# Unread TensorE products in the waits of a Mamba and mixture-of-experts block, and convolution taps in two parts

**Trace summary.** How to read it: one execution, slowest core, us unless ns; L and a number is a source line. 1 busy time by engine, 2 the same in 40 slices (tenths; PEclk the granted TensorE clock), 3 DMA queues, 4 the chain that set the end, 5 groups by cost and what they waited for, 6 DMA issues and landing times.

```text
span 201.5 us, 3851 instructions
## 1 busy us (share of the span) xinstructions
PE 158.1 (78%) x1302; PEld 114.2 (57%) x1302; DVE 141.4 (70%) x414; ACT 119.9 (60%) x275; POOL 106.3 (53%) x110
## 2 busy tenths in 40 slices
PE   0667599499589899979999997630385899899794
PEld 0443363344154476559997684200345899789794
DVE  3599949979989649894599996869588255242083
ACT  2277889989998994371558998812432352553200
POOL 5584999926923000194779996000477774563400
PEclk9996579759999999985699999995559699999999
DMA  5969910000000000000114323500015359615746
GB/s 160 341 199 257 259 59 0 0 3 0 0 0 0 0 5 2 0 5 0 67 57 174 121 104 125 192 0 0 13 52 159 92 138 256 169 19 166 255 172 250
DMA packets 15075, 19.49 MB, mean 97 GB/s; under 512 B 2512, under 2 KB 9936, under 8 KB 15056
## 3 DMA queue, kind: packets, MB, share of 16 engines
q1 hardware_dynamic: 13968, 17.94, 27.3%
q0 software_dynamic: 1088, 1.31, 3.2%
HBM read 12.69 MB, written 6.55 MB: 96 GB/s over the span
## 4 chain that ended last, share of the span: by engine, by line
PE 52%; ACT 20%; issue 12%; POOL 7%; DMA 5%; DVE 3%; SPq 1%; POOLq 0%; DVEq 0%; ACTq 0%
PE bank L979 10%; PE bank L1077 8%; PE bank L1096 6%; PE bank L869 6%; ACT xn L539 6%; ACT xhat L539 5%; PE bank L965 4%; POOL gate_z L496 4%; PE bank L1061 3%; ACT conv L637 3%; DMA y<-in_w_mod 2%; PE bank L897 2%; DMA gate_z<-norm_rows,slot_row 2%; PE bank L884 2%; PE bank L951 2%
## 5 line engine op out<-in xcount | busy, mean ns | idle before, releaser
L1175 DVE SCALAR_TENSOR_TENSOR conv<-u,vec,conv 128x1024 f32<-128x1024 f32 x24 | 38.2, 1600 | 5.4 <-ACT conv L637 4.9
L412 POOL TENSOR_TENSOR rstd<-var,minus_half 128x8 f32<-128x8 f32 (+1 forms) x16 | 21.3, 1331 | 20.8 <-DVE var L1160 14.0
L496 POOL DMA_INDIRECT gate_z<-norm_rows,slot_row x16 | 16.8, 1049 | 22.5 <-DVE slot_row L1367 17.9
L979 PE MATMUL bank<-wout_g,y 128*128 128x128 f32 x128 | 19.7, 318 | 0.4 <-DVE y L1291 0.4
L869 PE MATMUL bank<-xn_t,win_t 128*128 128x512 f32 x32 | 19.0, 708 | 1.0 <-ACT xn_t L564 1.0
L979 PEld LDWEIGHTS bank<-wout_g,y 128*128 128x128 f32 x128 | 18.2, 226 | 2.0 <-DVE y L1291 0.7
L539 ACT ACTIVATE xhat<-hs,neg_shift,rstd 128x128 f32<-128x128 f32 x28 | 11.5, 482 | 10.7 <-POOL neg_shift L414 10.7
L1077 PE MATMUL bank<-gate_z,conv 128*128 128x128 bf16 x288 | 16.6, 219 | 1.6 <-issue 1.6
L1096 PE MATMUL bank<-gate_z,experts 128*128 128x128 f32 x128 | 17.0, 287 | 0.9 <-issue 0.9
L1077 PEld LDWEIGHTS bank<-gate_z,conv 128*128 128x128 bf16 x288 | 16.1, 98 | 2.1 <-issue 2.1
L1096 PEld LDWEIGHTS bank<-gate_z,experts 128*128 128x128 f32 x128 | 15.8, 201 | 1.8 <-issue 1.8
(11 more groups left out here) (209 smaller groups left out, 357.9 us busy)
## 6 DMA issues: line engine op xcount, KB each, us to landing
experts<-in_w SPq DMA_DIRECT2D x48, 128.0 KB, 3.0
norm_rows<-xhat SPq DMA_DIRECT2D x8, 256.0 KB, 2.1
sum_rows<-hs SPq DMA_DIRECT2D x8, 256.0 KB, 2.2
hs<-sum_rows SPq DMA_DIRECT2D x8, 256.0 KB, 5.1
out<-hs SPq DMA_DIRECT2D x7, 256.0 KB, 2.1
xs<-in_x SPq DMA_DIRECT2D x3, 512.0 KB, 6.8
xs<-in_x SPq DMA_DIRECT2D x2, 256.0 KB, 3.4
y<-in_w_mod SPq DMA_DIRECT2D x1, 384.0 KB, 4.6
```

Source lines behind the costliest of these rows:

```text
L412: ins = pool.tensor_tensor(r, var[:, kind, b, j0:j0 + n], minus_half[:, 0:n], ALU.pow)
L496: pool.indirect_dma_start(out=picked[:, t // B, t % B, :], out_offset=None, in_=norm_rows, in_offset=bass.IndirectOffsetOnAxis(ap=slot_row ...
L979: ins = pe.matmul(out_bank[k1 % 2][:, k * D:(k + 1) * D], y_pair[:, k1 % 2, k // 2, m, (k % 2) * CH:(k % 2 + 1) * CH], wout_g[:, b, m, :], ...
L1175: dve.scalar_tensor_tensor(out=acc, in0=u[:, m, HALO - s:HALO - s + STEPS, :], scalar=conv_w[:, CONV_TAPS * (m + 1) - 1 - s:CONV_TAPS * (m ...
```

**Starting point.**

| what | before |
|---|---|
| median of 3 runs | 205.55 us |
| profiled execution: its own time, its span | 203.25 us, 201.5 us |
| busy: TensorE, VectorE, ScalarE, GpSimd | 158.1, 141.4, 119.9, 106.3 us |
| granted TensorE clock, mean of the execution | 0.89 |
| chain that ended last, by engine | TensorE 52%, ScalarE 20%, issue 12%, GpSimd 7%, DMA 5%, VectorE 3% |
| granted clock in 15 to 20, 20 to 25, 25 to 30 us | 0.70, 0.50, 0.77 |
| in 35 to 40, 40 to 45 us | 0.75, 0.57 |
| in 85 to 90, 90 to 95, 95 to 100 us | 0.87, 0.50, 0.61 |
| in 135 to 140, 140 to 145, 145 to 150, 155 to 160 us | 0.65, 0.50, 0.50, 0.70 |
| ScalarE busy in the 10 us from 30 us | 10.00 us |
| VectorE busy in the 10 us from 30 us, in the 20 us from 100 us | 9.86 us, 19.29 us |

**Computes.**

```python
sa, ca, ga, sb, cb, gb = (silu(c) @ wmod) split in six      # ga, gb held at |g| >= 0.25
h = layernorm(x) * (1 + ca) + sa
x = x + ga * mixer(h)
h = layernorm(x) * (1 + cb) + sb
x = x + gb * experts(h)

def mixer(x):                                   # D_INNER 256, D_STATE 16, D_CONV 4
    u, z = split(layernorm(x, gamma, beta) @ W_in.T)
    xc = silu(causal_depthwise_conv(u, conv_w, 4 taps) + conv_b)
    state = state @ A.T + u_t @ Bm.T            # scan over the 1024 tokens
    out = (xc + state @ Cm) * sigmoid(z)
    return x + out @ W_out.T

def experts(h):                                 # E 16, DFF 256, capacity 32 per batch
    probs = softmax over tokens of silu(h @ r1) @ r2
    weights, tokens = top_k(probs, 32), weights divided by their sum
    out_e = (silu(h[tokens] @ w1) * (h[tokens] @ w2)) @ w3
    return scatter-add of out_e * weights to the tokens
```

**Change tried.** Unread products (`unread`, in a helper `keep_busy` that makes one for each size given) are added to TensorE's stream at waits: between the power products and behind them at the start, ahead of the transposes of batches 0 to 2, behind the scan, between the first two units, behind the logits and in the waits of top-k, between the first transposes of gathered rows (there in place of two smaller ones), and ahead of the second group's transposes. The halo of `u` and ScalarE's copy that filled it are gone, and each tap is two VectorE instructions: one for the steps whose source is in the same chunk, one for the first s steps, whose source is in the chunk before. The last tap of the last batch is moved from ahead of the units to behind the second unit's gate products. ScalarE runs the second norm of batch 0 ahead of the copy of `into_pad`.

```diff
--- before.py
+++ after.py
@@ -136,8 +136,7 @@
         xn = sb("xn", [P, STEPS, D])
         xn_t = sb("xn_t", [P, 2, STEPS, CH])
 
-        HALO = CONV_TAPS - 1
-        u = sb("u", [P, M, HALO + STEPS, CH])
+        u = sb("u", [P, M, STEPS, CH])
         conv = sb("conv", [P, M, B, STEPS * CH])
         gate_z = sb("gate_z", [P, M, B, STEPS * CH])
         y = sb("y", [P, 2, M, W])
@@ -424,7 +423,6 @@
             pool.affine_select(out=select_last[:, :], in_=select_last[:, :], compare_op=ALU.not_equal,
                                fill=1.0, base=PAD, pattern=[[-1, P]], channel_multiplier=1
                                ).then_inc(const_ready, 1)
-            pool.memset(u[:, :, 0:HALO, 0:1], 0.0).then_inc(const_ready, 1)
             pool.memset(carry2[:, :, 0:1], 0.0).then_inc(const_ready, 1)
             pool.memset(carry1[:, :, 0:1], 0.0).then_inc(const_ready, 1)
 
@@ -613,10 +611,9 @@
             first_norm(1, 1)
             act.wait_ge(pow_mm, 4)
             act.activation(bin_w[:, :], small_bank[0:S, 0:D], ACT.Copy).then_inc(pow_ready, 1)
+            second_norm(0)
             act.wait_ge(pow_mm, 5)
             act.activation(into_pad[:, PAD:], small_bank[:, 0:P], ACT.Copy).then_inc(pow_ready, 1)
-
-            second_norm(0)
             transposed(0)
             for b in range(B):
                 n = 8 * b
@@ -625,15 +622,11 @@
 
                         n += 1
                         act.wait_ge(xz_mm, n)
-                        if b == 0:
-                            act.wait_ge(const_ready, 8)
-                        else:
+                        if b > 0:
                             act.wait_ge(conv_done, 2 * (b - 1) + m + 1)
                         src = xz_bank[(n - 1) % 4]
                         tiles = src[:, :].rearrange("p (j c) -> p j c", c=CH)
-                        act.activation(u[:, m, HALO + hf * HALF:HALO + (hf + 1) * HALF, :], tiles, ACT.Copy)
-                        if hf == 1:
-                            act.activation(u[:, m, 0:HALO, 1:], tiles[:, HALF - HALO:, 0:CH - 1], ACT.Copy)
+                        act.activation(u[:, m, hf * HALF:(hf + 1) * HALF, :], tiles, ACT.Copy)
                         act.activation(conv[:, m, b, hf * W:(hf + 1) * W], src[:, :], ACT.Identity,
                                        scale=conv_w[:, CONV_TAPS * (m + 1) - 1:CONV_TAPS * (m + 1)],
                                        bias=conv_b[:, m:m + 1]).then_inc(xz_read, 1)
@@ -768,6 +761,11 @@
                 pe.matmul(dest[:, 0:n], ident[:, :], win_t[:, 0:n], start=True, stop=True)
 
 
+            def keep_busy(dest, *sizes):
+
+                for n in sizes:
+                    unread(dest, n)
+
             pe.wait_ge(in_wmod, 16)
             for b in range(B):
                 pe.wait_ge(cond_rows_ready, b + 1)
@@ -786,8 +784,12 @@
                 pe.matmul(small_bank[0:S, n * S:(n + 1) * S], tb[:, n * S:(n + 1) * S], plain[:, r, k, :],
                           start=True, stop=True).then_inc(pow_mm, 1)
 
+            for n in (P, P, 2 * P):
+                pe.matmul(y_bank[:, 0:n], wmod[:, 0:P], wmod[:, 0:n], start=True, stop=True)
             for k in range(3):
                 power_product(0, k)
+                if k < 2:
+                    pe.matmul(y_bank[:, 0:P], wmod[:, 0:P], wmod[:, 0:P], start=True, stop=True)
 
             pe.wait_ge(in_bm, 16)
             pe.wait_ge(in_winx, 16)
@@ -801,6 +803,7 @@
             unread(y_bank, W)
             pe.wait_ge(pow_ready, 5)
             pe.matmul(small_bank[:, 0:P], bin_w[:, :], powers[:, 0, 0:P], start=True, stop=True).then_inc(pow_mm, 1)
+            keep_busy(y_bank, W)
 
             y1v = y1[:, :, :].rearrange("p b (C i) -> p b C i", i=STEPS)
             y2v = y2[:, :, :].rearrange("p b (g i) -> p b g i", i=STEPS)
@@ -848,9 +851,13 @@
             pe.wait_ge(in_win, 16)
             for b in range(B):
                 for hf in range(2):
-                    pe.wait_ge(xn_ready, 2 * b + hf + 1)
                     if b > 0:
                         pe.wait_ge(xnt_ready, 2 * (b - 1) + hf + 1)
+                    if b == 0 and hf == 1:
+                        keep_busy(y_bank, P, P, P)
+                    elif 0 < b < B - 1:
+                        keep_busy(tr_bank[hf], *((W, P, P) if hf == 0 else (P, P, P)))
+                    pe.wait_ge(xn_ready, 2 * b + hf + 1)
                     for k in range(HALF):
                         ins = pe.transpose(tr_bank[hf][:, k * P:(k + 1) * P], xn[:, hf * HALF + k, :],
                                            ident[:, :])
@@ -911,6 +918,7 @@
                         scan_product((2, 3, 5, 6)[k])
                         if k == 1:
                             scan_product(4)
+            keep_busy(tr_bank[0], P, P, P, P)
 
             pe.wait_ge(in_c, 16 * STEPS)
             pe.wait_ge(xz_read, 8 * B - 2)
@@ -984,6 +992,8 @@
             for n in range(UNITS + 4):
                 if n < UNITS:
                     states_out(n)
+                if n == 1:
+                    keep_busy(tr_bank[0], P, P)
                 if 1 <= n <= UNITS:
                     project(n - 1)
                 if 0 <= n - 3 < UNITS:
@@ -993,12 +1003,14 @@
             pe.wait_ge(in_r2, 32)
             pe.wait_ge(routed_ready, UNITS)
             logits().then_inc(logits_mm, 1)
-
-            pe.wait_ge(const_ready, 14)
+            keep_busy(ffn_bank[1], W, W, W, W, W, W, W, W)
+
+            pe.wait_ge(const_ready, 13)
             pe.wait_ge(found_ready, 1)
             pe.matmul(other_bank[:, 0:2 * CAPACITY], next_half[:, :], found[:, :], start=True, stop=True
                       ).then_inc(other_mm, 1)
 
+            keep_busy(ffn_bank[1], P, P, P)
             pick = ident[:, :].rearrange("p (b r q) -> p q r b", b=B, q=G)
             for what, src in enumerate((best_token, w_top)):
                 pe.wait_ge(weights_ready, what + 1)
@@ -1014,6 +1026,7 @@
                     pe.wait_ge(merged, 1)
                     pe.matmul(other_bank[:, 2 * CAPACITY:2 * CAPACITY + 1], next_half[:, :], half_sum[:, 0:1],
                               start=True, stop=True).then_inc(other_mm, 1)
+                    keep_busy(ffn_bank[1], W, P, P)
 
             def pick_transposes(g):
                 pe.wait_ge(picked_in[g], 16 * B)
@@ -1028,8 +1041,8 @@
                 for b in range(B):
                     pe.wait_ge(picked_first[b], 16)
                     pe.transpose(ptr_first[b][:, 0:P], picked[:, 0, b, :], ident[:, :]).then_inc(ptr_done, 1)
-                    if b % 2 == 1:
-                        unread(ffn_bank[1], W // 2)
+                    if b < B - 1:
+                        keep_busy(ffn_bank[1], W)
 
             def row_out(e):
 
@@ -1098,6 +1111,8 @@
                                         stop=True)
                 ins.then_inc(ffn_mm, 1)
                 if q == NEXT_ROWS[g]:
+                    if g == 0:
+                        keep_busy(scatter_bank[0], W)
                     pick_transposes(g + 1)
                 if 0 <= e - 2 < DE:
                     row_out(e - 2)
@@ -1172,10 +1187,11 @@
                 else:
                     dve.wait_ge(tap_done, 2 * (2 * b + m) + s - 1)
                 acc = conv[:, m, b].rearrange("p (j c) -> p j c", c=CH)
-                dve.scalar_tensor_tensor(out=acc, in0=u[:, m, HALO - s:HALO - s + STEPS, :],
-                                         scalar=conv_w[:, CONV_TAPS * (m + 1) - 1 - s:CONV_TAPS * (m + 1) - s],
-                                         in1=acc, op0=ALU.mult, op1=ALU.add
-                                         ).then_inc(tap_done if s < CONV_TAPS - 1 else conv_done, 1)
+                tap = conv_w[:, CONV_TAPS * (m + 1) - 1 - s:CONV_TAPS * (m + 1) - s]
+                same, chunk_on = (acc[:, s:, :], u[:, m, 0:STEPS - s, :]), (acc[:, 0:s, 1:], u[:, m, STEPS - s:, 0:CH - 1])
+                for out, seen in (chunk_on, same):
+                    ins = dve.scalar_tensor_tensor(out=out, in0=seen, scalar=tap, in1=out, op0=ALU.mult, op1=ALU.add)
+                ins.then_inc(tap_done if s < CONV_TAPS - 1 else conv_done, 1)
 
             def conv_taps(b, m):
                 for s in range(1, CONV_TAPS):
@@ -1276,7 +1292,6 @@
             conv_tap(B - 1, 1, 2)
             dve.wait_ge(scan_mm, 7)
             dve.tensor_tensor(columns(y1), columns(y1), tr_bank[1][:, :], ALU.add).then_inc(state_ready, 1)
-            conv_tap(B - 1, 1, 3)
 
             for n in range(UNITS + 1):
                 if n < UNITS:
@@ -1291,6 +1306,8 @@
                         dve.scalar_tensor_tensor(out=y_pair[:, n % 2, i], in0=gate_z[:, :, b, q * QC:(q + 1) * QC],
                                                  scalar=1.0, in1=sc_bank[q][:, :].rearrange("p (m t) -> p m t", m=M),
                                                  op0=ALU.add, op1=ALU.mult).then_inc(y_ready, 1)
+                if n == 1:
+                    conv_tap(B - 1, 1, 3)
                 if 1 <= n <= UNITS:
```

(6 more changed lines are left out.)

**Forecast.** ScalarE and TensorE alternate on the chain until 71 us, VectorE nearly full; TensorE and VectorE share the units. Gains 5 + 3 + 0.5 + 0.5 = 9 us gave about 196.5 us, range 192 to 201.5.

**After the run.** Change in run time: -4.0%.

The changed kernel takes 197.03 us, median of 4 runs (196.51 to 197.24), against 205.25 us before (204.18 to 205.83). The ratio is 0.9601, with a 95% interval of 0.9555 to 0.9648. Medians are over all executions, while ratios leave out the slow ones, those more than 1.5% above the fastest of their kernel. The traced execution took 196.51 us, with a span of 194.7 us.

What follows compares the result with a forecast made beforehand.

Steps and rivals of the forecast that it cites:

- main line: At TensorE's waits: added products do no work, but where the clock stays at 1.00 the real products behind them halve.
- start and projection: Stretch up to the units: of about 6.3 us, 5 us counted as gain, since VectorE becomes the limit.
- units: The eight units: TensorE gains over 4 us at full clock, the moved tap takes about 1.8 us; 3 us counted.
- top-k: Top-k's small products were to give 0.5 us.
- behind the gathers: Transposes there took 1.09 us at half clock; one product ahead may not hold it, so 0.5 us.
- batch 1's half clock: Projection: batch 1's four input products at 3.79 us against batch 2's 1.98 us; with transposes some 2.3 us gained.
- the halo copies of three batches: ScalarE's chain in the projection: 0.50 us each, two a batch, about 2.5 us gained with the issue gaps.
- the order of the norms: Start of the projection on ScalarE: norm before pad copy gives perhaps 0.5 us.
- VectorE as the next limit: Projection: splitting adds perhaps 0.15 us to each of 18 taps; VectorE becomes the limit, 5 of about 6.3 us count.
- moved tap: In the units: takes about 1.8 us of VectorE's waits, which end at 99.14 us; VectorE is full from there.
- The way to slower: Products fail to hold the clock and delay real ones, 24 split taps cost 0.3 us each: about 209 us; slower 0.05.

Runs made afterwards that it cites:

- second comparison: The unaltered changed kernel run again beside the kernel before, on another chip: 197.02 us against 204.4 us, ratio 0.9641.
- the second chip: Chip where the unaltered changed kernel was run again beside the kernel before: 197.02 us against 204.4 us, ratio 0.9641.

**Why the prediction was right, and where its terms were off.**

**The main cause is the granted clock, and most of it in the projection.** The change took the time from 205.25 to 197.03 us, and in a second comparison from 204.4 to 197.02 us. With all the added unread products taken out and everything else kept, the kernel took 201.9 us, where the kernel before took 204.4 us: of the 7.4 us of the second comparison, 4.9 us by the medians and 4.2 us by the ratios go with products that compute nothing. The mean granted clock of its trace was 0.90, against 0.89 before and 0.99 in the changed kernel. With only those of start and projection taken out it took 201.1 us in the second comparison, 4.1 us (by the ratios 3.6 us) more than with them. The prediction's main line, that these products act only by keeping the clock at 2.4 GHz so that the real ones behind them halve, is what the rows show: batch 1's first two input products fell from 3.79 to 1.98 us, the first W_out block from 3.78 to 2.05 us. (The forecast calls the former four products; the trace has two records for each, and the price, taken from the row's time, stays.) TensorE's two levels in this trace, 0.50 and 1.00, are those that the Trainium skill gives ("TensorE: Matmul & The Clock Gate", Part 1): half speed is the resting state and activity releases it.

**The hit of the time (196.5 forecast, 197.03 measured) is better than its sum.** The sum took 9 us off a median of 205.55 us. Between the two traced executions only 6.75 us came back, because the one of before took 203.25 us, 2.3 us below that median. So the closeness of the hit is in part luck: where the slower executions of the kernel before lost their time was not traced. Term by term, traces against forecast:

| term | forecast | traces |
|---|---|---|
| start and projection | 5 us | 3.9 us |
| units | 3 us | 2.1 us |
| top-k | 0.5 us | 0.45 us |
| behind the gathers | 0.5 us | 0.3 us |

**Projection, mis-sized by 1 us.** The forecast added 2.3 us for batch 1's half clock, about 1 us for batch 0, 2.5 us for the halo copies of three batches and 0.5 us for the order of the norms, 6.3 us in all, and took off 1.3 us for VectorE as the next limit. The first W_in products of the batches show where it came. Of batches 0 and 3 in the kernel before:

```profile
24.96 3.03 PE L869 MATMUL bank<-xn_t,win_t 128*128 128x512 f32 x4
...
69.38 1.98 PE L869 MATMUL bank<-xn_t,win_t 128*128 128x512 f32 x4 [0.48 <-ACT xn_t L564]
```

(batches 1 and 2 start at 40.18 and 56.58 us), and of batches 0, 2 and 3 in the changed kernel:

```profile
24.31 1.98 PE L876 MATMUL bank<-xn_t,win_t 128*128 128x512 f32 x4 [0.17 <-ACT xn_t L562]
...
52.43 1.98 PE L876 MATMUL bank<-xn_t,win_t 128*128 128x512 f32 x4 [0.49 <-ACT xn_t L562]
...
65.38 1.98 PE L876 MATMUL bank<-xn_t,win_t 128*128 128x512 f32 x4 [0.43 <-ACT xn_t L562]
```

(batch 1 at 38.00 us). Batch 0 became 1.53 us shorter and batch 1 1.97 us; batch 2 gave nothing (12.95 us instead of 12.80 us), though its halo copies are gone, too. The 0.65 us ahead of them are within the spread of the start between traces. The prices on ScalarE's path were also smaller than forecast. Of the kernel before, ScalarE in order of time:

```profile
28.55 0.50 ACT L636 ACTIVATE u<-bank 128x381 f32<-128x381 f32 x1
28.91 0.80 ACT L637 ACTIVATE conv<-bank,vec 128x512 f32<-128x512 f32 x1
...
42.29 0.60 ACT L634 ACTIVATE u<-bank 128x512 f32<-128x512 f32 x1 [0.35 <-PE bank L869]
...
44.00 0.60 ACT L634 ACTIVATE u<-bank 128x512 f32<-128x512 f32 x1 [0.44 <-PE bank L869]
```

and of the changed kernel:

```profile
25.47 0.60 ACT L629 ACTIVATE u<-bank 128x512 f32<-128x512 f32 x1 [0.51 <-PE bank L876]
...
39.44 0.62 ACT L629 ACTIVATE u<-bank 128x512 f32<-128x512 f32 x1
...
57.48 0.60 ACT L629 ACTIVATE u<-bank 128x512 f32<-128x512 f32 x1 [1.08 <-PE bank L876]
...
60.99 3.19 ACT L537 ACTIVATE xn<-hs,neg_shift,rstd 128x128 f32<-128x128 f32 x8 [0.39 <-POOL neg_shift L413]
```

A halo copy lasted 0.50 us, but the next instruction began 0.36 us after it started (28.55 to 28.91), so two a batch were worth 0.72 us, 2.2 us for three batches. ScalarE had gate copies to do while batch 1's slow products ran, and waited only 0.35 and 0.44 us for them. Of batch 1's 1.97 us that leaves some 1.25 us for the clock, an estimate, instead of 2.3 us. In batch 2 ScalarE then waited 1.08 us for TensorE (0.72 us before) and 0.39 us for GpSimd's power, which waits for VectorE's variance, so that the halo copies' time was not won there.

**VectorE as the next limit: right.** The forecast gave the split taps 0.15 us each, 2.7 us for 18; they cost 0.90, 1.22 and 0.76 us a batch, 2.9 us (12.53 against 11.63, 12.69 against 11.47, 8.52 against 7.76 us). VectorE then ran from 27.93 to 66.5 us, through three batches, without a wait, and its taps became 14% of the chain. With halo and whole taps back and the clock held the kernel took 197.4 us, not told apart from 197.0 us; in its trace projection and scan were 1.2 us longer and the units 1.1 us shorter, so that the two-part taps win in one place what they lose in the other. Without the unread products, the other parts together still gave 1.5% (ratio 0.9846). Which of them did is not known: with the products in place, neither the whole taps nor the tap put back in its old place changed the time by more than the runs can tell apart. The Trainium skill's advice to keep the count of VectorE instructions low ("VectorE: DVE Perf Modes", Rules for kernel authors) fits the split: in batch 2, with only small GpSimd instructions beside it, 6 more instructions over nearly the same elements cost 0.76 us.

**Units, mis-sized by 0.9 us.** The forecast was that TensorE gains over 4 us, that the moved tap takes about 1.8 us of VectorE's waits, and that VectorE is full from there, 3 us in all. The tap is where it went wrong: in two parts, beside GpSimd's work, it took 2.42 us. With whole taps, still moved and with the clock held, it took 1.28 us and the units 40.69 us, 3.2 us less than before, which is the forecast's gain. With the tap in two parts put back ahead of the units, it took 2.51 us and the units 41.31 us, 0.5 us less than in its new place. The rest was right: the two waits for W_out that were gone (2.68 and 2.23 us) were replaced by VectorE's own queue, which from 84.36 us ran without a wait, and its unit takes about 4.05 us (92.47, 96.53, 100.59, 104.64 us for the residuals) as it did before. Whether the six small products there are needed is open: without them one W_out block took 3.54 us and the units 0.2 us longer (197.5 us in all), since VectorE was at the moved tap meanwhile. In the trace without any added product two blocks took 3.8 us and the units 43.9 us, as before.

**Top-k and behind the gathers: of the right size, but too small to judge alone.** The forecast was 0.5 us for each, with the doubt that one product would not hold the clock behind the gathers. In this trace it did: the transposes took 0.66 us instead of 1.09 us. But traces with the same code there differ by 0.9 us in top-k and gathers and by 1.5 us in the experts. In the former all six traces with added products (25.01 to 25.90 us) lie below the two without (25.98 and 26.24 us), in the latter they overlap, so that the first 0.5 us is likely and the second not shown. The chain there went over to GpSimd, whose 16 gathers are 8% of the span's chain in the changed kernel.

**The way to slower did not come, though part of it is in the traces.** The fear was that products stand at half speed ahead of real ones and that 24 split taps cost 0.3 us each, 209 us, a figure that the forecast does not add up. The taps cost 0.19 us each (42.7 against 38.2 us busy). At the start the clock did fall. In the changed kernel's trace that hit two wide unread products near 17 us, which the kernel before has as well (3.66 us, where full speed gives 1.98 us). In the trace from the second chip it hit an added one and the first transposes behind it (1.06 us instead of 0.63 us):

```profile
21.18 1.79 PE L761 MATMUL bank<-win_t,ident 128*128 128x512 f32 x2
22.76 1.06 PE L862 MATMUL bank<-ident,xn 128*128 128x128 f32 x4
```

There the first W_in product came at 25.35 us, later than the 24.96 us of the kernel before, and yet the kernel took 197.0 us. Whether the products at the start are worth anything by themselves was not tried; over all traces the first W_in product came no earlier with them (24.31 to 25.35 us) than without (24.73 to 24.96 us).

**What to carry to other kernels.**

Where the granted clock shows half speed in a stretch whose chain runs through TensorE, products into an unread bank placed at its waits can give that stretch its short products back; price the gain by the waits that the next engine has for those products, not by the products alone. Look then at which engine is full in that stretch, for it takes over at once: here VectorE did, and moving work from ScalarE to it won 1.2 us in the projection and lost 1.1 us in the units, where the tap in two parts stood beside GpSimd's work.

**What the runs showed of the hardware.**

The clock did not need a long idle stretch to fall. In the kernel before it was at full speed until about 88.7 us, and TensorE's longest idle gap since 70 us was 0.98 us, ahead of small products at 87.01 us; it then stayed at 0.50 until about 98.9 us although TensorE was busy nearly all the time. Engines in stretches of 5 us (busy us and instructions of PE, PEld, DVE, ACT and POOL, then granted clock, DMA share, GB/s), kernel before:

```profile
85.00:90.00 5.00, 3.57 (x35) 2.48 (x36) 4.52 (x6) 3.68 (x7) 4.72 (x8) 0.87 0.02 5
90.00:95.00 5.00, 5.00 (x31) 4.78 (x31) 2.29 (x7) 1.35 (x3) 3.01 (x3) 0.50 0.00 0
```

and without the six unread products there, the others kept:

```profile
85.00:90.00 5.00, 4.43 (x32) 4.31 (x32) 4.86 (x7) 2.28 (x4) 3.29 (x3) 0.66 0.00 0
90.00:95.00 5.00, 5.00 (x52) 4.64 (x51) 4.83 (x22) 2.14 (x6) 3.33 (x4) 1.00 0.00 0
```

The half clock lasted about 10 us in one and about 3.4 us in the other, for much the same stream of products. With the six products there, the clock stayed at 1.00 from 85 to 100 us in five traces of five, and without them it fell in three of three. So one trace of such a kernel does not tell what a fall of the clock costs: without any added product the executions of one kernel spread from 199.5 to 203.6 us.
